# Attention with a gated feed-forward on eight cores: a rearranged opening, with the second batch's context in a place of its own

## The edit

Both contexts are loaded at the start, each into its own place, and the small weights no longer wait for the first context. The keys of group 0 are loaded in two parts (1024 context columns, then the rest) and group 0's units are ordered by key range. The bias of `v` is added by TensorE (a product of a one-row matrix), the projection of `v` moves ahead of the context's values, and ScalarE copies it out. The low parts of the own queries and keys move from VectorE to GpSimd. GpSimd spreads the queries of group 1 before it forms the low parts of the second batch element's keys. Three units of group 1 stand ahead of the first shift, and twelve instead of nine stand ahead of the mixed part. The loads of the keys of groups 2 and 3 and the store of the shift stand ahead of the stores of the second batch element's keys.

```diff
-EARLY = 9
+EARLY = 12
-WARM_FROM, WARM_LAST = 28, 4
+WARM_FROM, AHEAD, WARM_LAST = 28, 3, 3
+    FIRST_UNITS = [("cross", qt, i, 2 * half + kc) for half in range(2) for i in range(GROUP) for qt in range(2) for kc in range(2)]
+    HALF = 1024
-    HEAD_UNITS = 2 * QUARTERS
+    HEAD_UNITS = 4
-    FIRST_UNITS_IN = [[2, 2, 2, 2, 2, 1, 2, 1, 3], [2, 2, 2, 2, 1, 1, 0, 0, 3]]
+    FIRST_UNITS_IN = [[2, 1, 2, 1, 2, 1, 2, 1, 3], [2, 1, 1, 1, 1, 1, 1, 1, 3]]
-    RING = [("unit", 0, u) for u in range(NU)] + [("shift", 0, 0)] + [("unit", 1, u) for u in range(EARLY)]
+    RING = [("unit", 0, u) for u in range(NU)] + [("unit", 1, u) for u in range(AHEAD)] + [("shift", 0, 0)]
+    RING += [("unit", 1, u) for u in range(AHEAD, EARLY)]
-        later_k = probs_flat[:, 0:2 * KEYS].rearrange("p (a n) -> p a n", a=2)
-        later_q = xn[:, 0:2, :].rearrange("p t c -> p (t c)")
+        later_k = up_lo[:, 1:NE, :].rearrange("p e h -> p (e h)")[:, 0:2 * KEYS].rearrange("p (a n) -> p a n", a=2)
+        ctx_of = [ctx_in, probs_flat[:, 0:TC]]
+        later_raw = probs_flat[:, GROUP * PAIR * T:GROUP * PAIR * T + KEYS]
-        LATER_AT = [2, 8, 11, 14, 16]
+        LATER_AT = [5, 9, 12, 15, 17]
+        FIRST_CV = 8
-        CV_AT = list(range(18, 30))
+        CV_AT = list(range(19, 32))
...
             sp.dma_start(ctx_in[0:CK, :], ctx_t[0]).then_inc(ctx_loaded[0], DMA)
-            sp.wait_ge(ctx_loaded[0], DMA)
             sp.dma_start(wb[:, :], w["wb"]).then_inc(wb_in, DMA)
             sp.dma_start(fb[:, :], w["fb"]).then_inc(fb_in, DMA)
+            sp.wait_ge(ctx_zeroed, 1)
+            sp.dma_start(ctx_of[1][0:CK, :], ctx_t[1]).then_inc(ctx_loaded[1], DMA)
             sp.wait_ge(q_rows_zeroed, 1)
             sp.wait_ge(cq_lo, 1)
             load_query_rows(0, slice(CROSS, CROSS + 1), cross_rows_in)
+            sp.wait_ge(ck_hi, HALF // 512)
+            load_keys(0, slice(T, T + HALF), first_keys_in)
             sp.wait_ge(ck_hi, NCK)
-            load_keys(0, slice(T, KEYS), kx_in[0])
-            for b in range(1, B):
-                sp.wait_ge(cv_ps, NCV)
-                sp.dma_start(ctx_in[0:CK, :], ctx_t[b]).then_inc(ctx_loaded[b], DMA)
+            load_keys(0, slice(T + HALF, KEYS), kx_in[0])
             sp.wait_ge(qk_lo, 1)
             load_query_rows(0, slice(SELF, SELF + 1), own_rows_in)
             load_keys(0, slice(0, T), first_own_in)
             load_keys(1, slice(0, KEYS), kx_in[1])
             load_queries(1)
+            for g in range(2, GROUPS):
+                load_keys(g, slice(0, KEYS), kx_in[g])
+            store_shift(0)
             for n, cols in enumerate(LATER_COLS):
                 sp.wait_ge(later_lo, n + 1)
-                sp.dma_start(k_rows[:, :, cols], later_k[:, :, cols]).then_inc(later_k_stored, DMA)
-            store_shift(0)
-            for g in range(2, GROUPS):
-                load_keys(g, slice(0, KEYS), kx_in[g])
+                sp.dma_start(k_rows[:, :, cols], later_k[:, :, cols].bitcast(F32)).then_inc(later_k_stored, DMA)
...
             qk_job(0, *a_bank[2])
-            for ch in range(NCH):
-                cv_chunk(0, ch, *s_bank[ch // 4 % BANKS])
             pe.wait_ge(wb_in, DMA)
+            pe.wait_ge(row_set, 2)
             after_read("m", v_done, 1)
             for t in range(SUB):
-                mm = pe.matmul(ps_m[:, t * C:(t + 1) * C], xn_t[:, t * P:(t + 1) * P], wv, start=True, stop=True)
+                cols = ps_m[:, t * C:(t + 1) * C]
+                pe.matmul(cols, xn_t[:, t * P:(t + 1) * P], wv, start=True, stop=False)
+                mm = pe.matmul(cols, first_row, bv_row, start=False, stop=True)
             mm.then_inc(v_ps, 1)
+            for ch in range(FIRST_CV):
+                cv_chunk(0, ch, *s_bank[ch // 4 % BANKS])
...
                 if u >= WARM_FROM:
                     keep_warm()
+                if FIRST_CV + u < NCH:
+                    cv_chunk(0, FIRST_CV + u, *s_bank[(FIRST_CV + u) // 4 % BANKS])
...
-            shift_job(0)
-            for u in range(EARLY - GROUP):
+            for u in range(AHEAD):
                 unit(1, u)
                 keep_warm()
-                for ch in range(len(CV_AT), NCH) if u == 2 else ():
-                    cv_chunk(1, ch, *s_bank[(CV_BANK + ch // 4) % BANKS])
+            shift_job(0)
+            for u in range(AHEAD, EARLY - GROUP):
+                unit(1, u)
+                keep_warm()
...
+            act.wait_ge(v_ps, 1)
+            for b in range(B):
+                a = act.activation(v[b][:, NCH:NCH + 2, :, 0:D],
+                                   ps_m[:, b * 2 * C:(b + 1) * 2 * C].rearrange("p (t h d) -> p t h d", h=H, d=D), ACT.Copy)
+            a.then_inc(v_done, 1)
...
-            qk(a_bank[2])
-            dve.wait_ge(v_ps, 1)
-            dve.wait_ge(wb_in, DMA)
-            for b in range(B):
-                a = nc.vector.tensor_tensor(v[b][:, NCH:NCH + 2, :, 0:D],
...
-            a.then_inc(v_done, 1)
             dve.wait_ge(head_mask_set, 3)
             dve.wait_ge(cross_rows_in, 3 * DMA)
...
+            spread_queries(0)
+            spread_queries(1)
+            for n, cols in enumerate(LATER_COLS):
+                pool.wait_ge(later_hi, n + 1)
...
+                nc.gpsimd.tensor_tensor(later_k[:, 1, cols], later_raw[:, cols], later_k[:, 0, cols].bitcast(F32),
+                                        ALU.subtract).then_inc(later_lo, 1)
...
+            spread_queries(2)
...
-            spread_queries(0)
-            for n, cols in enumerate(LATER_COLS):
...
-            spread_queries(1)
-            spread_queries(2)
             split_weights(0)
```

More of the change, by code:

```diff
@@ L111, in layer @@
     UNITS = [("cross", qt, i, kc) for i in range(GROUP) for qt in range(2) for kc in range(QUARTERS)]
+    FIRST_UNITS = [("cross", qt, i, 2 * half + kc) for half in range(2) for i in range(GROUP) for qt in range(2) for kc in range(2)]
+    HALF = 1024
+    assert 2 * QW <= HALF
     OWN_UNITS = [("self", qt, i, 0) for qt in range(2) for i in (0, 2)]
-    CROSS_UNITS, UNITS = UNITS, UNITS + OWN_UNITS
+    CROSS_UNITS, UNITS = UNITS, FIRST_UNITS + OWN_UNITS
     NU = len(UNITS)
@@ L229, in layer @@
         w_raw = ctx_in[:, 0:w["ffn_w"].shape[2]]
+        first_row = y_t[:, 0:P]
         ps_s = psum("ps_s", [P, BANKS, 512])
@@ L247, in probs_at @@
             return probs_of[step if step < 2 else (step - 2) % 3]
-        later_k = probs_flat[:, 0:2 * KEYS].rearrange("p (a n) -> p a n", a=2)
-        later_q = xn[:, 0:2, :].rearrange("p t c -> p (t c)")
+        later_k = up_lo[:, 1:NE, :].rearrange("p e h -> p (e h)")[:, 0:2 * KEYS].rearrange("p (a n) -> p a n", a=2)
+        ctx_of = [ctx_in, probs_flat[:, 0:TC]]
+        later_raw = probs_flat[:, GROUP * PAIR * T:GROUP * PAIR * T + KEYS]
+        raw_q = [xn[:, 2 * b:2 * b + 2, :].rearrange("p t c -> p (t c)") for b in range(B)]
         TR, HW = B * T, M * B * T
@@ L307, in layer @@
         cv_ps, cv_done, v_ps, v_done = sem("cv_ps"), sem("cv_done"), sem("v_ps"), sem("v_done")
+        first_keys_in, row_set, ctx_zeroed = sem("first_keys_in"), sem("row_set"), sem("ctx_zeroed")
         kx_in = [sem(f"kx{g}_in") for g in range(GROUPS)]
@@ L357, in layer @@
         WEIGHED_AT = [(5, 1), (5, 3), (6, 1), (6, 3), (7, 2), (8, 0)]
-        CV_AT = list(range(18, 30))
+        CV_AT = list(range(19, 32))
+        assert len(CV_AT) == NCH
         block = ctx.enter_context(nc.Block())
@@ L374, in load_keys @@
                 for a, part in enumerate(KEY_PARTS):
-                    if done is kx_in[0] and a == 2 and cols.start == T:
+                    if done is first_keys_in and a == 2:
+                        sp.wait_ge(ck_lo, HALF // 512)
+                    if done is kx_in[0] and a == 2:
                         sp.wait_ge(ck_lo, NCK)
@@ L538, in unit @@
                     if u == 0:
+                        pe.wait_ge(first_keys_in, 3 * DMA)
+                    if u == GROUP * HEAD_UNITS:
                         pe.wait_ge(kx_in[0], 3 * DMA)
@@ L642, in ck_job @@
                 k0, k1 = n * 512, min((n + 1) * 512, TC)
-                pe.matmul(bank[:, 0:k1 - k0], wc[:, 0:C], ctx_in[:, k0:k1], start=True, stop=True).then_inc(ck_ps, 1)
+                pe.matmul(bank[:, 0:k1 - k0], wc[:, 0:C], ctx_of[b][:, k0:k1], start=True, stop=True).then_inc(ck_ps, 1)
             def cv_chunk(b, ch, name, bank):
@@ L650, in cv_chunk @@
                 keys = P if ch < NCH - 1 else TAIL
-                mm = pe.matmul(bank[0:keys, at * C:(at + 1) * C], ctx_in[:, ch * P:ch * P + keys],
+                mm = pe.matmul(bank[0:keys, at * C:(at + 1) * C], ctx_of[b][:, ch * P:ch * P + keys],
                                wc[:, C:2 * C], start=True, stop=True)
@@ L884, in exp @@
                 number, d = SCORE_NO[s, k], s % STEPS
-                if k == 0 and s in (2, 3):
+                if k == 0 and s == 1:
+                    act.wait_ge(later_lo, len(LATER_COLS))
+                elif k == 0 and s in (2, 3):
```

(58 more changed lines are left out.)

## The program it belongs to

```python
D = C // H                                   # C = 128, H = 16, D = 8; T = 256 tokens; 1601 context rows of 64
xn = layernorm(x)
q, k, v = heads(xn @ Wq + bq), heads(xn @ Wk + bk), heads(xn @ Wv + bv)
att = where(causal, q @ k.T * scale, -inf)
y = softmax(att) @ v
qc, kc, vc = heads(xn @ Wcq + bcq), heads(ctx @ Wck + bck), heads(ctx @ Wcv + bcv)
y = y + softmax(qc @ kc.T * scale) @ vc
x = x + tanh(g_xattn) * (y @ Wp + bp)
x = x + tanh(g_ffn) * mixture_of_8_experts_top_2(layernorm(x))
```

## Where the time went without the edit

| what | value |
|---|---|
| time, median of 3 runs | 290.24 us (289.12 to 290.32) |
| the profiled execution's own time; span of its slowest core | 290.61 us; 288.8 us |
| spans of the eight cores | 285.6 to 288.8 us |
| PE, DVE, ACT, POOL busy over the span | 95%, 74%, 64%, 41% |
| DVE work between the last low key part and the query spread: the bias added to `v` | 0.76 us, from 19.32 us |
| first key loads issued | 15.48 us |
| context of the second batch element issued | 18.41 us |
| PE, 60 to 150 us | busy 100% of the time |

### Its profile

The page is one execution under the profiler, slowest core; times in us unless marked ns, Lnnn a source line. Parts: engine busy times, 40 slices in busy tenths (PEclk is TensorE's granted clock), DMA queues, the critical chain, the costliest instruction groups (busy, mean ns, idle before and its releaser), DMA issues.

```text
span 288.8 us, 5368 instructions; the slowest of 8 cores (285.6 to 288.8 us)
## 1 busy us (share of the span) xinstructions
PE 273.9 (95%) x1983; PEld 185.5 (64%) x1983; DVE 213.5 (74%) x570; ACT 185.4 (64%) x366; POOL 118.0 (41%) x129
## 2 busy tenths in 40 slices
PE   8979969999999999999999999999999879999993
PEld 2466945566766766666675666675455679888882
DVE  6369987998987988888887999896010266647985
ACT  1345305466855876677576666686999748978870
POOL 5296940641940850680690393050230060001451
PEclk9999989999999999999999999999999999989988
DMA  5176859203004103302400600300320000080001
GB/s 126 47 152 135 195 103 182 82 1 111 1 2 150 60 0 109 101 0 83 133 0 4 206 0 3 82 2 2 83 75 0 0 2 0 5 268 23 1 2 36
DMA packets 8693, 18.56 MB, mean 64 GB/s; under 512 B 1743, under 2 KB 4528, under 8 KB 8666
## 3 DMA queue, kind: packets, MB, share of 16 engines
q1 hardware_dynamic: 8666, 18.21, 24.5%
HBM read 11.07 MB, written 2.18 MB: 46 GB/s over the span
## 4 chain that ended last, share of the span: by engine, by line
PE 79%; DVE 15%; ACT 3%; issue 1%; POOL 0%; DVEq 0%; ACTq 0%; POOLq 0%
PE ps_s L507 19%; PE ps_y L586 16%; PE ps_a L553 10%; DVE max_x L1063 9%; PE ps_m L553 4%; PE ps_m L758 3%; PE ps_a L691 3%; PE ps_a L692 3%; PE ps_a L695 3%; PE ps_s L724 2%; PE ps_s L722 2%; PE ps_s L721 2%; ACT probs L899 1%; DVE kx L1140 1%; PE ps_a L559 1%
## 5 line engine op out<-in xcount | busy, mean ns | idle before, releaser
L1063 DVE TENSOR_REDUCE max_x<-ps_a 128x1 f32<-128x400 f32 (+1 forms) x188 | 98.1, 564 | 11.4 <-PE ps_a L553 10.8
L899 ACT ACTIVATE probs<-ps_s 128x512 f32<-128x512 f32 x154 | 81.1, 612 | 26.5 <-PE ps_s L507 26.0
L507 PE MATMUL ps_s<-q,kx 128*128 128x512 f32 x223 | 92.0, 426 | 0.1
L553 PE MATMUL ps_a<-kx,q 128*128 128x400 f32 (+1 forms) x188 | 67.5, 377 | 3.1 <-DMA kx<-k_parts 2.0
L507 PEld LDWEIGHTS ps_s<-q,kx 128*128 128x128 f32 x223 | 41.1, 188 | 23.9 <-ACT probs L899 11.2
L1373 POOL TENSOR_SCALAR q<-q_rows,head_mask 128x512 fp32r<-128x512 f32 (+1 forms) x32 | 47.0, 1485 | 17.0 <-DMA q_rows<-q_parts 17.0
L553 PEld LDWEIGHTS ps_a<-kx,q 128*128 128x128 f32 x188 | 35.9, 191 | 12.7 <-DVE max_s L1067 4.3
L1063 DVE TENSOR_REDUCE max_x<-ps_m 128x1 f32<-128x400 f32 (+1 forms) x68 | 38.4, 565 | 6.4 <-PE ps_m L553 6.4
L899 ACT ACTIVATE k_parts<-ps_s 128x512 f32<-128x512 f32 x69 | 36.4, 614 | 9.4 <-PE ps_s L507 9.2
L586 PE MATMUL ps_y<-probs,v 128*9 128x256 f32 (+1 forms) x576 | 37.0, 380 | 0.1
L1384 POOL TENSOR_SCALAR_AFFINE_SELECT probs<-probs 128x512 f32<-128x512 f32 x11 | 7.0, 637 | 71.7 <-ACT probs L899 71.7
(11 more groups left out here) (199 smaller groups left out, 427.2 us busy)
## 6 DMA issues: line engine op xcount, KB each, us to landing
ctx_in<-in_ffn_w SPq DMA_DIRECT2D x8, 512.0 KB, 4.3
kx<-k_rows SPq DMA_DIRECT2D x12, 232.1 KB, 3.0
kx<-k_parts SPq DMA_DIRECT2D x9, 232.1 KB, 4.6
k_rows<-probs SPq DMA_DIRECT2D x3, 512.0 KB, 7.6
q_rows<-q_parts SPq DMA_DIRECT2D x21, 64.0 KB, 2.7
q<-gate_rows SPq DMA_DIRECT2D x2, 512.0 KB, 5.9
probs<-gate_rows SPq DMA_DIRECT2D x2, 512.0 KB, 7.6
ctx_in<-in_ctx_t SPq DMA_DIRECT2D x2, 406.5 KB
```

The costliest lines, as they stand in the source:

```text
L507: pe.matmul(out, chunk, rows, start=True, stop=True).then_inc(scores_ready, 1)
L553: mm = pe.matmul(out[:, 0:width], q_n[:, i, CROSS, qt * P:(qt + 1) * P], kx[:, g, k0:k0 + width], start=True, stop=True)
L899: act.activation(out, score_banks[score_bank(number)].rearrange("p (i n) -> p i n", n=width), ACT.Exp, scale=SCALE).then_inc(exp_done, 1)
L1063: nc.vector.tensor_reduce(out, src, AX_X, ALU.max).then_inc(unit_reduced, 1)
```

## Timing with the edit

Slower: a run takes 1.4% more time than it did.

| kernel | median | ratio to the kernel before, 95% interval |
|---|---|---|
| before | 289.68 us (289.00 to 290.32, 4 runs) | 1 |
| changed | 293.66 us (293.23 to 294.73, 4 runs) | 1.0137 (1.0102 to 1.0171) |

The change made the kernel 1.4% slower. The profiled execution of the changed kernel took 294.08 us. Its cores view (span, mean granted clock), which answers the earlier trace rows: the fastest and the slowest core of the changed kernel.

The account below looks back on a forecast made before the run. Two waits were taken as the bound: the start of VectorE's first reductions, and TensorE's idle time around the shift with its slow clock. 290.24 - 1.8 - 2.0 - 1.3 + 0.3 = 285.4 us, range 283.2 to 288.2 us.

Parts of the forecast that it names:

- The opening 1.8 us earlier: Before group 0's first reduction on VectorE: with work and loads taken off the path, it starts 1.8 us earlier.
- TensorE kept busy ahead of the shift, so no slow clock, 2.0 us: Ahead of the first shift: three units fill TensorE's idle time, the slow clock goes, 2.0 us gained on the slowest core.
- The store of the shift no longer behind key traffic, three more units done, 1.3 us: Between shift and first scores: store shares no queue with key stores, three more units done before; 1.3 us survives.
- The bias on TensorE, 0.3 us: On TensorE: four small bias matmuls are added, costing 0.3 us.
- The strongest way to a slower kernel: GpSimd's spread too late for the three units: Group 1's GpSimd spreads at 41 us or later: TensorE idles some 4 us, slow clock on all cores, about 292.5 us.

## Afterwards

### Why the prediction was wrong

The forecast was 285.4 us, a gain of 4.8 us; the kernel took 293.66 us, 4.0 us more than before. The main cause is two orders that the change made, one on GpSimd and one in the queue that issues the DMAs. First, GpSimd's subtractions for the second batch element, which ran from 27.9 to 33.3 us before, run from 37.2 to 42.6 us now, beside VectorE's last three operations on the first shift (formed from the maxima of the first group, and needed before its real scores). These take 3.63 instead of 0.50 us and leave TensorE idle 3.56 us, with a mean clock of 0.56 from 40 to 45 us on the slowest core. Second, 1.86 MB of key stores, issued from 29.7 us before, go out behind the shift's store, ahead of group 2's query loads. These then land in 8.1 us, where it was 3.0 us before, group 2's queries are ready at 64.3 instead of 59.3 us, and TensorE is idle another 2.3 us. With the subtractions held until the shift was formed and the query loads put ahead of the stores, the kernel took 287.22 us, 6.4 us less and 1.0% below the kernel before; with the subtractions held alone it took 292.90 us, with the loads ahead alone 291.28 us, and stayed slower than before. With GpSimd's subtractions early again and the queue's order as in the changed kernel it took 294.95 us, and group 2 began as late as in the changed kernel: so the second loss comes from the queue's order and not from the place of the subtractions.

Step by step:

- **The opening 1.8 us earlier.** The first reduction came at 20.3 to 20.4 us on five of the eight cores and at 21.4 us on the other three; before, it came at 20.95 to 22.09 us. The mean over the cores is 21.59 us before and 20.70 after, so the term was worth 0.9 us. The rest was a cost of the change that I had not looked for: GpSimd's fill of the ones in the keys now ran beside VectorE's normalization of the input, which took 2.22 instead of 1.11 us on every core. With the fill held until the normalization was done the term is 2.25 us on the mean (21.59 - 19.34).
- **TensorE kept busy ahead of the shift, so no slow clock, 2.0 us.** This is the step that failed. The three units of group 1 did stand ahead of the shift and ran, but VectorE's three operations on the shift took 3.1 us longer, and the clock dropped on all eight cores (0.56 to 0.84 from 40 to 45 us), where it had dropped on four before. The sum has no term for this delay: I priced VectorE's small operations by their durations before, without asking what GpSimd would be doing beside them. With the subtractions held until the shift was formed, TensorE waited at most 0.8 us for it and the clock stayed at 1.00 from 40 to 50 us on all cores. The size of the term was also too large: the drop of before cost 1.2 to 1.6 us in the stretch behind the shift (3.7 to 4.1 us where the clock was 0.66, 2.5 to 2.6 us on the cores where it was 1.00).
- **The store of the shift no longer behind key traffic, three more units done, 1.3 us.** The part on the store was misread. The 4.1 us from the store to the first scores on the slowest core were the slow clock, which the term above already counts: four cores of the same kernel took 2.5 to 2.6 us with the same stores in the queue, TensorE had no idle time ahead of these scores on any of the eight, and with the queue cleared and the shift on time it was 2.6 us again. What the three more units gave no run isolates. With the three obstacles out of the way (the kernel of 285.38 us below) the first scores came 3.6 us earlier on the latest core (45.61 and 41.98 us) and the kernel was 4.7 us faster, so by estimate some 1.1 us may be theirs. And I counted only what the stores leave and not what they move ahead of: the next loads in the same queue, those of group 2's queries, for which the sum has no term either. Earlier scores are worth nothing when the next group cannot start before 64.4 us.
- **The bias on TensorE, 0.3 us.** No run isolates it; it is small beside the rest.
- **The strongest way to a slower kernel: GpSimd's spread too late for the three units.** I gave it 292.5 us, close to what was measured, but for another reason. It was the right engine and the right slow clock, but the wrong collision. The spread (GpSimd's masking of group 1's queries) ended at 37.3 us on the slowest core, and TensorE waited 0.2 us for it; it was what GpSimd did next that hurt. Only with the spread put back behind the subtractions did TensorE wait for it (0.9 to 2.5 us), and that kernel took 294.95 us.

The first collision could have been read before. On four cores of the kernel before (0, 2, 5 and 7), one of the same three operations already took 1.13 to 1.27 us beside a GpSimd tensor_tensor, when the next group's shift was formed. On core 0 (1.20 instead of 0.16 us, and both end at 61.2 us):

```profile
59.88 1.28 POOL L1397 TENSOR_TENSOR up_lo<-ctx_in,up_hi 128x512 fp32r<-128x512 f32 x1
...
59.98 1.20 DVE L1077 TENSOR_SCALAR neg_max<-max_s 128x8 f32<-128x8 f32 x1
```

With the subtractions held, the query loads ahead of the stores and the fill held until the normalization was done, the kernel took 285.38 us. That is the forecast sum, but in part by luck: the opening gave more than its term, the slow clock less, and the store nothing. It shows that the order of work can give the gain, not that each price was right.

GpSimd's operations hold VectorE's here: each of the three on the shift takes about as long as one of the subtractions (1.26 us), and one of the four of the normalization as long as the fill. The Trainium skill's page "SBUF — State Buffer", section "Who interferes with whom", has a rule for both collisions: VectorE's copies, casts and tensor_scalar can use a port pair that GpSimd shares, a tensor_tensor with both inputs in SBUF contends with a GpSimd instruction that reads SBUF, whoever is first keeps the pair for a whole instruction, and on trn2 tensor_reduce never contends. The traces agree beside the subtractions and the fill: tensor_reduce 0.19 us beside the subtractions, tensor_scalar, cast and tensor_tensor 1.26, 1.19 and 1.18 us, and a tensor_scalar of 1.645 us beside a fill of 1.65 us. They do not agree everywhere: beside GpSimd's spread of group 2's queries the same three operations took 0.38, 0.17 and 0.18 us, all within one GpSimd instruction.

That loads wait behind stores of the same queue is what the landing times show, 8.1 us behind the stores and 2.1 us ahead of them. The Trainium skill's page "DMA: Bandwidth & Descriptors", section "Queues, rings and completion order", says that each DMA engine takes the descriptors of a ring in order; the two times agree with it.

### What to carry to other kernels

When work is moved on GpSimd, look at what VectorE does in the new place as well as in the old: a chain of tiny VectorE operations on the critical path can pay a whole GpSimd instruction for each (here 3 x 1.2 us instead of 0.5). When large stores are moved in a queue, list every load that will now stand behind them and when it is needed. And where two waits lie one behind the other, test the removal of both together: here the single edits gave 0.8 and 2.4 us, and the pair 6.4. Before a long stretch is put down to a queue, look whether the engine waited in it at all, and compare a core that ran it at full clock: here 4.1 us at 0.66 were 2.5 us at 1.00, with the same queue.

### What the runs showed of the hardware

- A GpSimd instruction that only writes holds a VectorE tensor_scalar as long as one that reads does: 1.645 us beside the fill of 1.65 us, 1.26 us beside the subtractions of 1.26 us.
- Not every overlap holds VectorE fully. In the changed kernel group 2's shift was formed at 63.1 to 63.9 us, beside GpSimd's spread (tensor_scalar with a mask column, 1.55 us each), and the same three VectorE operations took 0.38, 0.17 and 0.18 us. But the spread can hold them too: with the spread put back behind the subtractions, one operation took 0.53 to 0.75 us on five cores and ended within 0.03 us of the spread's end. What decides between the two, no run here tells.
- The clock can cost more than the idle time itself, but its drop does not follow from the length of the idle time alone. In the changed kernel TensorE was busy throughout from 65 to 70 us, yet at a mean granted clock of 0.71, behind 2.3 us of idle time; another core, behind 2.0 us in the same place, stayed at 1.00. In the kernel before, all eight cores were idle 2.52 us ahead of the shift; four then dropped to a mean of 0.66 from 40 to 45 us and four stayed at 1.00.
